# Graph attention in fp32: x is transposed by VectorE in 32x32 blocks instead of by TensorE

**Profile.** The page is one execution under the profiler, slowest core; times in us unless marked ns, Lnnn a source line. Parts: engine busy times, 40 slices in busy tenths (PEclk is TensorE's granted clock), DMA queues, the critical chain, the costliest instruction groups (busy, mean ns, idle before and its releaser), DMA issues.

```text
span 1252.4 us, 29768 instructions
## 1 busy us (share of the span) xinstructions
PE 1220.3 (97%) x9606; PEld 1167.2 (93%) x9606; DVE 825.8 (66%) x2955; ACT 809.8 (65%) x2693; POOL 456.3 (36%) x647
## 2 busy tenths in 40 slices
PE   4999999999999999999999999999999999999995
PEld 3999999999999999999999999999999999999995
DVE  2566666666666676676666666666666666666664
ACT  2666666666666666666666666666666666666663
POOL 1233333333333333333333333333333333333331
PEclk9999999999999999999999999999999999999996
DMA  4011111111111111111111111111111111111100
GB/s 129 21 40 54 39 39 47 45 39 47 44 39 46 46 39 46 46 39 43 49 39 40 52 39 39 52 39 39 52 39 39 52 39 39 52 39 39 47 20 26
DMA packets 58258, 55.24 MB, mean 44 GB/s; under 512 B 23808, under 2 KB 58240, under 8 KB 58240
## 3 DMA queue, kind: packets, MB, share of 16 engines
q1 hardware_dynamic: 58240, 55.01, 14.5%
HBM read 29.82 MB, written 25.17 MB: 44 GB/s over the span
## 4 chain that ended last, share of the span: by engine, by line
PE 97%; DVE 1%; DMA 1%; ACT 0%; SPq 0%; issue 0%; POOLq 0%; ACTq 0%; POOL 0%; DVEq 0%
PE b_ps L421 9%; PE b_ps L420 9%; PE b_ps L422 9%; PE sc_ps L435 9%; PE pc_ps L446 8%; PE o_ps L420 6%; PE o_ps L421 5%; PE o_ps L422 5%; PE a_ps L420 4%; PE a_ps L422 4%; PE c_ps L422 4%; PE c_ps L420 4%; PE pc_ps L420 4%; PE pc_ps L422 4%; PE a_ps L421 4%; PE c_ps L421 4%
## 5 line engine op out<-in xcount | busy, mean ns | idle before, releaser
L299 ACT CAST pt_hi<-pc_ps 128x512 fp32r<-128x512 f32 (+1 forms) x256 | 110.0, 482 | 328.9 <-PE pc_ps L446 328.9
L281 ACT ACTIVATE probs<-neg_scores,neg_max 128x128 f32<-128x128 f32 x768 | 301.7, 397 | 4.2 <-DVE neg_max L350 1.1
L261 POOL TENSOR_TENSOR probs<-probs,prob_inv 128x768 f32<-128x768 f32 x128 | 188.4, 1472 | 311.6 <-DVE prob_inv L400 311.6
L350 DVE CUSTOM_DVE_ANT_0 neg_scores<-sc_ps,edge_bias 128x128 f32<-128x128 f32 x768 | 172.5, 287 | 52.2 <-PE sc_ps L435 52.1
L239 POOL TENSOR_TENSOR x_bf<-x_in,out_bias 128x384 f32<-128x384 f32 x128 | 128.2, 1002 | 180.2 <-DVE resid L363 163.4
L395 DVE TENSOR_TENSOR ctx_lo<-pc_ps,ctx_hi 64x384 fp32r<-64x384 f32 x256 | 142.1, 555 | 44.8 <-ACT ctx_hi L311 43.1
L389 DVE TENSOR_SCALAR normed<-resid,mean_var,rstd 128x384 f32<-128x384 f32 x128 | 61.4, 480 | 138.2 <-POOL rstd L255 138.2
L281 ACT ACTIVATION_READ_ACCUMULATOR probs<-neg_scores,neg_max 128x1 f32 x768 | 146.5, 191 | 0.0
L420 PE MATMUL b_ps<-wv_hi,xt_hi 128*128 128x384 f32 x384 | 141.2, 368 | 0.0
L420 PE MATMUL o_ps<-wf_hi,ctx_hi 128*128 128x384 f32 x384 | 131.2, 342 | 4.4 <-DVE ctx_lo L395 4.4
L421 PE MATMUL o_ps<-wf_hi,ctx_lo 128*128 128x384 f32 x384 | 130.9, 341 | 0.0
(11 more groups left out here) (89 smaller groups left out, 3493.0 us busy)
## 6 DMA issues: line engine op xcount, KB each, us to landing
x_in<-in_x_dram SPq DMA_DIRECT2D x128, 192.0 KB, 2.4
out_dram<-normed SPq DMA_DIRECT2D x128, 192.0 KB, 1.9
adj_in<-in_adj_dram SPq DMA_DIRECT2D x128, 16.0 KB, 2.0
stage_q<-in_L_gnn_Wq_dram SPq DMA_DIRECT2D x1, 576.0 KB, 3.9
stage_k<-in_L_gnn_Wk_dram SPq DMA_DIRECT2D x1, 576.0 KB, 5.0
stage_v<-in_L_gnn_Wv_dram SPq DMA_DIRECT2D x1, 576.0 KB, 6.8
stage_f<-in_L_gnn_Wf_dram SPq DMA_DIRECT2D x1, 576.0 KB, 8.1
bf_row<-in_L_gnn_bf_dram SPq DMA_DIRECT2D x1, 192.0 KB, 6.5
```

Source lines behind the costliest of these rows:

```text
L261: nc.gpsimd.tensor_tensor(p, p, r, ALU.mult).then_inc(probs_done, 1)
L281: last = nc.scalar.activation(probs[:, s.half(0), cols], neg_scores[:, cols], ACT.Exp, scale=-1.0, bias=neg_max[:, s.half(0), h:h + 1], ac ...
L350: last = nc.vector.tensor_tensor_reduce(out=neg_scores[:, cols], in0=sc_ps[:, here], in1=edge_bias[:, s.half(0), :], scale=-1.0, scalar=FL ...
```

**Old kernel.**

- median of three runs: 1252.68 us (1252.04 to 1253.38)
- profiled execution: 1254.57 us, span 1252.4 us
- granted TensorE clock: 0.992
- PE busy: 1220.3 us, 97%
- DVE busy: 825.8 us, 66%
- ACT busy: 809.8 us, 65%
- POOL busy: 456.3 us, 36%
- DMA: 55.24 MB, 14.5% of 16 engines
- PE share of the chain that ended last: 97%

**Task.**

```python
q = _heads(x @ Wq + bq); k = _heads(x @ Wk + bk); v = _heads(x @ Wv + bv)
scores = jnp.einsum('bhqd,bhkd->bhqk', q, k) / np.sqrt(64)
probs = softmax(scores + jnp.where(adj, 0.0, -9e15)[:, None])
ctx = jnp.einsum('bhqk,bhkd->bhqd', probs, v)   # heads merged to (128, 128, 384)
out = layernorm(x + ctx @ Wf + bf)
```

**Modification.** x is loaded a second time, by four DMAs for each graph, into x_quads: partition 32*quad + r holds row 32*i + r of the graph, features 96*quad to 96*quad + 95, for i from 0 to 3. One VectorE instruction for each graph transposes all 32x32 blocks of this tile into xt_full in SBUF, from which xt_hi and xt_lo are then made, as before from a_ps. The features come to lie on the partitions in another order (partition 32*quad + k of chunk c holds feature 96*quad + 32*c + k), and the rows of Wq, Wk and Wv are loaded in the same order. TensorE's three transposes of x per graph are gone, and so is the use of a_ps for them. The VectorE instruction stands between the masked maxima and pt_lo.

```diff
@@ -23,6 +23,9 @@
 HEAD = 64
 HEADS = HID // HEAD
 CH = HID // 128
+QUADS = 4
+QUAD = TOK // QUADS
+QF = HID // QUADS
 GROUP = 2
 RING = 4
 NEG = -9000000000000000.0
@@ -44,11 +47,11 @@
 
         return self.n + d if self.near is None else self.near[self.j + d]
 
-    def turn(self, d, ring):
+    def turn(self, d, ring, step=16):
 
         if self.turns is None:
-            return 16 * ((self.n + d) // ring) + 16
-        return self.turns[ring, (self.j + d) // ring]
+            return step * ((self.n + d) // ring) + step
+        return self.turns[ring, (self.j + d) // ring, step]
 
     def has(self, d):
 
@@ -78,7 +81,7 @@
         slot(Slot(n, n % RING, None, None))
     with engine.Fori(LOOP_FROM, LOOP_TO, RING) as base:
         counts = {d: engine.snap(base + d) for d in near}
-        dma = {(ring, k): engine.snap(base * (16 // ring) + (16 * k + 16)) for ring, k in turns}
+        dma = {(ring, k, step): engine.snap(base * (step // ring) + step * (k + 1)) for ring, k, step in turns}
         for j in range(RING):
             slot(Slot(base, j, counts, dma))
     for n in range(LOOP_TO, LAST):
@@ -116,6 +119,8 @@
         minus_half = sb("minus_half", [128, 1])
 
         x_in = sb("x_in", [TOK, RING, HID])
+        x_quads = sb("x_quads", [128, RING, QUADS, QF])
+        xt_full = sb("xt_full", [128, 2, CH, TOK])
         x_bf = sb("x_bf", [TOK, RING, HID])
         adj_in = sb("adj_in", [TOK, RING, TOK], U8)
         edge_bias = sb("edge_bias", [TOK, 2, TOK])
@@ -163,12 +168,13 @@
 
         x_loaded = [sem(f"x_loaded{j}") for j in range(RING)]
         adj_loaded = [sem(f"adj_loaded{j}") for j in range(RING)]
+        x_quads_loaded = [sem(f"x_quads_loaded{j}") for j in range(RING)]
         stored = [sem(f"stored{j}") for j in range(2)]
 
         scores_done = sem("scores_done")
         pt_done = [sem(f"pt_done{i}") for i in range(2)]
         qk_done = [sem(f"qk_done{c}") for c in range(CH)]
-        ctx_done, proj_done, xt_done, v_done = sem("ctx_done"), sem("proj_done"), sem("xt_done"), sem("v_done")
+        ctx_done, proj_done, v_done = sem("ctx_done"), sem("proj_done"), sem("v_done")
 
         exp_done = sem("exp_done")
         pt_hi_done = [sem(f"pt_hi_done{i}") for i in range(2)]
@@ -177,6 +183,7 @@
 
         masked = [sem(f"masked{p}") for p in range(CH)]
         pt_lo_done = [sem(f"pt_lo_done{i}") for i in range(2)]
+        xt_done = sem("xt_done")
         ctx_lo_done, xt_lo_done, v_lo_done = sem("ctx_lo_done"), sem("xt_lo_done"), sem("v_lo_done")
         inv_done, resid_done, stats_done = sem("inv_done"), sem("resid_done"), sem("stats_done")
         mean_done, normed_done = sem("mean_done"), sem("normed_done")
@@ -191,8 +198,18 @@
 
         @block.sync
         def _(sp):
-            for w, W in (("q", Wq), ("k", Wk), ("v", Wv), ("f", Wf)):
-                sp.dma_start(stage[w][:], W.rearrange("(c p) n -> p c n", p=128)).then_inc(w_loaded[w], 16)
+            def x_quads_load(graph, j):
+                for quad in range(QUADS):
+                    sp.dma_start(x_quads[quad * QUAD:(quad + 1) * QUAD, j],
+                                 x[graph].rearrange("(i r) (quad f) -> quad r i f", i=QUADS, quad=QUADS)[quad],
+                                 ).then_inc(x_quads_loaded[j], 16)
+
+            for w, W in (("q", Wq), ("k", Wk), ("v", Wv)):
+                for quad in range(QUADS):
+                    sp.dma_start(stage[w][quad * QUAD:(quad + 1) * QUAD],
+                                 W.rearrange("(quad c k) n -> quad k c n", quad=QUADS, c=CH)[quad],
+                                 ).then_inc(w_loaded[w], 16)
+            sp.dma_start(stage["f"][:], Wf.rearrange("(c p) n -> p c n", p=128)).then_inc(w_loaded["f"], 16)
             for w, b in (("q", bq), ("k", bk), ("v", bv)):
                 sp.dma_start(b_col[w][:], b.rearrange("(c p) -> p c", p=128),
                              allow_slow_non_contiguous=True).then_inc(biases_loaded, 16)
@@ -202,8 +219,11 @@
                 if s.has(5):
                     jx = (s.j + 1) % RING
                     if s.after(-1):
+                        long_met(sp, s, x_quads_loaded[jx], 64)
+                        sp.wait_ge(xt_done, s.at(2))
+                    x_quads_load(s.at(5), jx)
+                    if s.after(-1):
                         long_met(sp, s, x_loaded[jx], 16)
-                        sp.wait_ge(xt_done, s.at(2))
                         sp.wait_ge(x_bf_done, s.at(2))
                     sp.dma_start(x_in[:, jx, :], x[s.at(5)]).then_inc(x_loaded[jx], 16)
                 if s.has(4):
@@ -260,7 +280,7 @@
                     r = prob_inv[:, s.half(0), :].unsqueeze(2).to_broadcast([TOK, HEADS, TOK])
                     nc.gpsimd.tensor_tensor(p, p, r, ALU.mult).then_inc(probs_done, 1)
 
-            slots(pool, slot, near=range(-1, 6), turns=((RING, 0), (RING, 1)))
+            slots(pool, slot, near=range(-1, 6), turns=((RING, 0, 16), (RING, 1, 16)))
 
         @block.scalar
         def _(act):
@@ -269,7 +289,7 @@
                 if w == "q":
                     act.wait_ge(q_scaled, 1)
                 else:
-                    act.wait_ge(w_loaded[w], 16)
+                    act.wait_ge(w_loaded[w], 16 if w == "f" else 64)
                 nc.scalar.copy(w_hi[w][:], stage[w][:]).then_inc(w_hi_made, 1)
             act.wait_ge(q_scaled, 2)
             act.wait_ge(biases_loaded, 64)
@@ -316,8 +336,10 @@
                     qk_biased(s, 2)
                 if s.has(4):
                     act.wait_ge(xt_done, s.at(5))
+                    if s.after(0):
+                        act.wait_ge(v_done, s.at(1))
                     nc.scalar.copy(xt_hi[:, s.parity(0), :, s.half(0) * TOK:(s.half(0) + 1) * TOK],
-                                   a_ps[:, 0:HID].rearrange("p (c t) -> p c t", c=CH)).then_inc(xt_hi_done, 1)
+                                   xt_full[:, s.half(0)]).then_inc(xt_hi_done, 1)
                 if s.has(1):
                     act.wait_ge(v_done, s.at(2))
                     nc.scalar.copy(v_hi[:, s.half(1), :], b_ps[:, 0:HID]).then_inc(v_hi_done, 1)
@@ -327,7 +349,7 @@
         @block.vector
         def _(dve):
             pc3 = pc_ps[:, 0:CH * 256].rearrange("p (c n) -> p c n", c=CH)
-            dve.wait_ge(w_loaded["q"], 16)
+            dve.wait_ge(w_loaded["q"], 64)
             nc.vector.tensor_scalar(stage["q"][:], stage["q"][:], 0.125, None, ALU.mult).then_inc(q_scaled, 1)
             dve.wait_ge(biases_loaded, 64)
             nc.vector.tensor_scalar(b_col["q"][:], b_col["q"][:], 0.125, None, ALU.mult).then_inc(q_scaled, 1)
@@ -369,6 +391,14 @@
                     dve.wait_ge(scores_done, s.at(1))
                     for p in range(CH):
                         masked_max(s, p)
+                if s.has(4):
+                    long_met(dve, s, ident_made, 1)
+                    dve.wait_ge(x_quads_loaded[s.j], s.turn(4, RING, 64))
+                    if s.after(-2):
+                        dve.wait_ge(xt_hi_done, s.at(3))
+                        dve.wait_ge(xt_lo_done, s.at(3))
+                    nc.vector.transpose(xt_full[:, s.half(0)].rearrange("p c (i r) -> p i c r", i=QUADS),
+                                        x_quads[:, s.j].rearrange("p i (c k) -> p i c k", c=CH)).then_inc(xt_done, 1)
                 if s.has(-1):
                     for part, cols in enumerate((slice(0, 512), slice(512, 768))):
                         dve.wait_ge(pt_hi_done[part], s.at(0))
@@ -402,7 +432,7 @@
                     dve.wait_ge(xt_hi_done, s.at(5))
                     cols = slice(s.half(0) * TOK, (s.half(0) + 1) * TOK)
                     nc.vector.tensor_tensor(xt_lo[:, s.parity(0), :, cols],
-                                            a_ps[:, 0:HID].rearrange("p (c t) -> p c t", c=CH),
+                                            xt_full[:, s.half(0)],
                                             xt_hi[:, s.parity(0), :, cols].bitcast(F32),
                                             ALU.subtract).then_inc(xt_lo_done, 1)
                 if s.has(1):
@@ -410,7 +440,7 @@
                     nc.vector.tensor_tensor(v_lo[:, s.half(1), :], b_ps[:, 0:HID],
                                             v_hi[:, s.half(1), :].bitcast(F32), ALU.subtract).then_inc(v_lo_done, 1)
 
-            slots(dve, slot, near=range(-1, 9), turns=((2, -2), (2, -1)))
+            slots(dve, slot, near=range(-1, 9), turns=((2, -2, 16), (2, -1, 16), (RING, 1, 64)))
 
         @block.tensor
         def _(pe):
@@ -454,7 +484,7 @@
                 if i == 0:
                     if s.has(3):
                         pe.wait_ge(xt_lo_done, s.at(4))
-                    else:
+                    if s.after(-1):
                         pe.wait_ge(qk_made[0], s.at(2))
                 elif i == 1 and s.after(0):
                     pe.wait_ge(v_lo_done, s.at(1))
@@ -483,17 +513,6 @@
```

(15 more changed lines are left out.)

**Effect.** The kernel needs nearly the same time, 0.5% more.

The changed kernel took 1259.24 us (median of five, 1258.01 to 1261.04) against 1252.68 us before. The ratio is 1.005, with a 95% interval of 1.0037 to 1.0063: slower by about 6.6 us. The span of the profiled execution rose from 1252.4 to 1257.4 us, at a granted clock of 0.992 in both. The spans differ by 5.0 us, the medians by 6.6: the profiled execution before was itself 1.9 us above its median, so 1.6 us of the 6.6 are in no trace.

What follows compares the result with a forecast made beforehand. TensorE was taken to bound the kernel; per slot, 0.32 us saved against 0.35 us coming back gave plus 0.03 us, about 4 us in all, with perhaps a microsecond at the start: 1257 us, range 1235 to 1292.

Steps and rivals of the forecast that it cites:

- forecast 4 us for the slots: Over all slots of the loop: 0.35 us coming back against 0.32 saved, plus 0.03 us a slot, about 4 us in all.
- 0.35 us lost: TensorE at the context products: 0.25 us waiting for pt_lo and 0.1 us for the first matmul after a stop, each slot.
- 0.32 us saved: TensorE's queue without the x transposes: the second matmul of b_ps at 603.18 in place of 603.50, 41 us over 128 slots.
- faster: VectorE's pass holds it only 0.4 us and the restart is hidden: 0.17 us a slot kept, 1231 us; chance of faster 0.37.
- little room ahead of the context: VectorE between pt_lo's end at 610.01 and the context at 610.31: 0.25 us free after 0.05 us for the semaphore.
- a pass of 4-byte elements over 128x384: VectorE's block transpose between the masked maxima and pt_lo: at one element per cycle it takes 0.5 us.
- feared half rate: VectorE's transpose of 4-byte elements at half rate: 0.95 us, adding 0.48 us a slot, some 1314 us.
- TensorE's wait: TensorE ahead of the context products, waiting for pt_lo behind the 0.5 us block transpose: 0.25 us a slot.
- the restart: TensorE's first matmul after a stop: 0.1 us extra, estimated from the first of a_ps, up to 364 ns against 287.
- the start costs a microsecond: At the kernel's start, the longer list of DMA issues may cost a microsecond.

**Why the prediction was right.**

The forecast was 1257 us, slightly slower, and 1259.2 us was measured against 1252.7 us before. The mechanism was the forecast one; how close the number came is in part luck. The forecast 4 us for the slots are 128 times the difference of two nearly equal terms, 0.35 us lost and 0.32 us saved, and an error of 0.05 us in either moves the time by 6 us and can turn its sign. The forecast itself gave faster a chance of 0.37.

The main cause of the outcome is where VectorE's block transpose stands. It is put in front of pt_lo (the low part of the transposed probabilities), for which TensorE's context products wait, and it lengthens the way from scores to context by 0.28 us and the first context matmul by 0.075 us in every slot of the loop. That gives back all of the 0.33 us that TensorE saves by not transposing x. With the transpose moved into VectorE's idle time before the normalisation, and nothing else changed, the kernel took 1215.1 us, 3.2% less than the kernel without the change; the slot fell from 9.454 to 9.086 us. With the transpose added at its place to the old kernel, and TensorE's transposes kept, it took 1293.8 us against 1254.4. The loss is thus about 0.35 us a slot and the gain about 0.33 us, each seen without the other.

- That TensorE sets the time, and the three transposes are worth 0.32 us a slot: right. The slot with the block transpose out of the way is 0.334 us shorter. Of that about 0.25 us are the transposes and 0.09 us the matmul behind them, which took 0.26 us to the next start and now takes 0.17. Their busy time alone (3 times 275 ns by the records) would have misled: the records overlap, and their sum is more than the distance between starts.
- That VectorE is 66% busy but has little room ahead of the context: right. Pt_lo ended 0.30 us before the context. The prediction took 0.05 us of it for the semaphore and 0.25 us as free; where TensorE waits, the context starts 0.10 us after pt_lo's end, so 0.20 us were free. This error alone would have made the wait 0.30 us.
- That a pass of 4-byte elements over 128x384 takes as long as the other passes of that size, and holds the engine for 0.5 us: right. Its record is 574 ns long, and pt_lo starts 0.495 us later after the maxima. The feared half rate of 0.95 us did not come. The two passes of pt_lo were read as 0.5 us each; they have 512 and 256 columns and hold VectorE for 0.60 and 0.33 us before the change, which changes nothing in the sum.
- That TensorE's wait is 0.25 us and the restart 0.1 us: 0.28 and 0.075 us, 0.355 together for the 0.35 forecast. Here errors met: the room was 0.05 us smaller than read and the maxima start 0.02 us later, but the two passes of pt_lo, from the start of the first to the end of the second, took 0.98 us in place of 1.02. Why they did no run shows; they also did with the block transpose merely added to the old kernel.
- That the slots add 4 us: 3.9 us from the first scores to the last (4.6 without the slot in which the clock had fallen before).
- That the start costs a microsecond: somewhat too little. The first scores came at 36.9 us in place of 35.1. Most of it is the longer list of DMA issues ahead of the biases, which makes the first VectorE instructions that need the biases 2.4 us later: with Wq, Wk and Wv loaded in one DMA each the kernel took 1257.8 us, and the first scores came at 34.8 us. In two other kernels with the longer list they came at 36.4 and 36.0, so this share is known only as 1.2 to 2.1 us.
- Not foreseen: the low-part pass over x became nearly three times as long, 558 to 1480 ns, as both of its inputs now lie in SBUF and GpSimd reads SBUF at the same time. In this case's traces it ends 0.41 us after the GpSimd instruction, as if it had stood still until then; with one input in PSUM it took 558 ns under the same GpSimd instruction, and with both in SBUF but no GpSimd instruction beside it 559 and 558 ns. The Trainium skill says so in "SBUF — State Buffer", section "Who interferes with whom": a VectorE instruction with two SBUF inputs contends with a GpSimd instruction that reads SBUF. The trace agrees with it. The forecast survived, because VectorE had been idle for 0.40 us before the maxima and for 0.57 us before the residual, which took up the 0.95 us but for 0.02. With the input in PSUM the kernel took 1257.5 us, about 2 us less.

**What to carry to other kernels.**

When work is moved from the engine that is full to one that is not, its cost is decided by the place in the second engine's order: ask which result of that engine the full one needs next, and how long it lies ready, and count that slack in place of the share of busy time. The same 0.5 us gave 1259 us ahead of pt_lo and 1215 us in an idle stretch 1.8 us later. And on a pipelined engine look at distances between starts, as here a delay of 0.28 us in every slot of the loop was, but for one slot, in no row of the view of waits.

**What the runs showed of the hardware.**

- A block transpose of 128x384 fp32 on VectorE has a record of 574 ns and holds the engine for 0.495 us. Elementwise passes of 128 partitions hold it for 0.58 to 0.60 us at 512 columns and 0.33 us at 256 (pt_lo), so the transpose, with 384, costs about what its size suggests. The Trainium skill gives 311 ns for 128x128 in bf16 ("VectorE: DVE Perf Modes", section "The three transpose paths"); no run here has that shape.
- A VectorE pass with two SBUF inputs took 1.50 us in place of 0.56 under a GpSimd product of 1.47 us over SBUF, which itself stayed at 1.47 us. With both inputs in SBUF and GpSimd idle it took 0.56 us.
- A matmul of 128x256 behind a wait took 0.19 us to the next start in place of 0.12, and one behind fp32 transposes (128x384) 0.26 in place of 0.17.
